# Four layer norms on one Trainium2 core: the spread of 1/sqrt(variance) by diagonal matrices replaced by a full-width variance and a power on GpSimd

## The edit

In `layer_norm` the variance of each chunk becomes one 128x512 matmul with the same averaging matrix, so that it stands on all 128 partitions. ScalarE adds eps while it copies the variances from PSUM to SBUF, GpSimd raises them in place to a tile of -0.5, and VectorE multiplies the centred chunk by the result. The identity, the diagonals, the ones, the second set of matmuls, the square root and the reciprocal are gone, and the two passes are one pipeline over the chunks, with the variances two chunks and the scaling three chunks behind. The bias is added to `res_t` by chunk instead of in one instruction.

```diff
--- before.py
+++ after.py
@@ -61,36 +61,27 @@
 
 def layer_norm(nc, stage, res_t, xn_t, avg_d, ident_d, bias_d):
 
-
-
-
-
-    LAG = 2
+    VAR_LAG, SCALE_LAG = 2, 3
     with ExitStack() as ctx:
         pl = Place(nc, ctx, stage)
         avg = pl.sb("avg", [P, P])
-        ident = pl.sb("ident", [P, P])
-        ones = pl.sb("ones", [P, P])
         bias = pl.sb("bias", [P, 1])
         sq = pl.sb("sq", [P, 4, BANK])
-        std = pl.sb("std", [P, NT])
-        diag = pl.sb("diag", [P, 4, 4, P])
+        std = pl.sb("std", [P, 4, BANK])
+        eps = pl.sb("eps", [P, 1])
+        power = pl.sb("power", [P, BANK])
         mean = pl.ps("mean", [P, 4, BANK])
-        var = pl.ps("var", [P, NT])
-        rstd = pl.ps("rstd", [P, 2, BANK])
+        var = pl.ps("var", [P, 4, BANK])
         const_in = pl.sem("const_in")
-        filled = pl.sem("filled")
         mean_full = pl.sem("mean_full")
         centred = pl.sem("centred")
         squared = pl.sem("squared")
         var_full = pl.sem("var_full")
-        eps_added = pl.sem("eps_added")
+        filled = pl.sem("filled")
+        shifted = pl.sem("shifted")
         rooted = pl.sem("rooted")
-        inverted = pl.sem("inverted")
-        spread = pl.sem("spread")
-        rstd_full = pl.sem("rstd_full")
         done = pl.sem("done")
-        CONSTS = 32 if bias_d is None else 48
+        CONSTS = 16 if bias_d is None else 32
 
         def chunk(c):
             return slice(c * BANK, (c + 1) * BANK)
@@ -99,7 +90,6 @@
             @block.sync
             def _(eng):
                 eng.dma_start(avg[:, :], avg_d).then_inc(const_in, 16)
-                eng.dma_start(ident[:, :], ident_d).then_inc(const_in, 16)
                 if bias_d is not None:
                     eng.dma_start(bias[:, :], bias_d).then_inc(const_in, 16)
                 eng.wait_ge(const_in, CONSTS)
@@ -107,63 +97,61 @@
             @block.tensor
             def _(eng):
                 eng.wait_ge(const_in, CONSTS)
-                for c in range(CH + LAG):
+                for step in range(CH + VAR_LAG):
+                    c = step
                     if c < CH:
                         if c >= 4:
                             eng.wait_ge(centred, c - 3)
                         eng.matmul(mean[:, c % 4, :], avg[:, :], res_t[:, chunk(c)], start=True, stop=True).then_inc(mean_full, 1)
-                    if c >= LAG:
-                        k = c - LAG
-                        eng.wait_ge(squared, k + 1)
-                        for t in range(4):
-                            mm = eng.matmul(var[:, 4 * k + t:4 * k + t + 1], sq[:, k % 4, t * P:(t + 1) * P], avg[:, 0:1],
-                                            start=True, stop=True)
-                        mm.then_inc(var_full, 1)
-                eng.wait_ge(filled, 1)
+                    c = step - VAR_LAG
+                    if c >= 0:
+                        eng.wait_ge(squared, c + 1)
+                        if c >= 4:
+                            eng.wait_ge(shifted, c - 3)
+                        eng.matmul(var[:, c % 4, :], avg[:, :], sq[:, c % 4, :], start=True, stop=True).then_inc(var_full, 1)
+
+            @block.scalar
+            def _(eng):
+                eng.wait_ge(filled, 2)
+                for step in range(CH + VAR_LAG):
+                    c = step
+                    if c < CH:
+                        eng.wait_ge(centred, c + 1)
+                        if c >= 4:
+                            eng.wait_ge(var_full, c - 3)
+                        eng.activation(sq[:, c % 4, :], xn_t[:, chunk(c)], ACT.Square).then_inc(squared, 1)
+                    c = step - VAR_LAG
+                    if c >= 0:
+                        eng.wait_ge(var_full, c + 1)
+                        if c >= 4:
+                            eng.wait_ge(done, c - 3)
+                        eng.activation(std[:, c % 4, :], var[:, c % 4, :], ACT.Identity, bias=eps[:, :]).then_inc(shifted, 1)
+
+            @block.vector
+            def _(eng):
+                eng.memset(eps[:, :], 1e-5).then_inc(filled, 1)
+                eng.memset(power[:, :], -0.5).then_inc(filled, 1)
+                for step in range(CH + SCALE_LAG):
+                    c = step
+                    if c < CH:
+                        eng.wait_ge(mean_full, c + 1)
+                        eng.tensor_tensor(xn_t[:, chunk(c)], res_t[:, chunk(c)], mean[:, c % 4, :], ALU.subtract).then_inc(centred, 1)
+                    c = step - SCALE_LAG
+                    if c >= 0:
+                        if bias_d is not None:
+                            if c == 0:
+                                eng.wait_ge(const_in, CONSTS)
+                            eng.wait_ge(centred, c + 1)
+                            eng.tensor_scalar(res_t[:, chunk(c)], res_t[:, chunk(c)], bias[:, 0:1], None, ALU.add)
+                        eng.wait_ge(rooted, c + 1)
+                        eng.tensor_tensor(xn_t[:, chunk(c)], xn_t[:, chunk(c)], std[:, c % 4, :], ALU.mult).then_inc(done, 1)
+
+            @block.gpsimd
+            def _(eng):
+                eng.wait_ge(filled, 2)
                 for c in range(CH):
-                    eng.wait_ge(spread, c + 1)
-                    if c >= 2:
-                        eng.wait_ge(done, c - 1)
-                    eng.matmul(rstd[:, c % 2, :], ones[:, :], diag[:, c % 4, :, :].rearrange("p a b -> p (a b)"),
-                               start=True, stop=True).then_inc(rstd_full, 1)
-
-            @block.scalar
-            def _(eng):
-                for c in range(CH):
-                    eng.wait_ge(centred, c + 1)
-                    if c >= 4:
-                        eng.wait_ge(var_full, c - 3)
-                    eng.activation(sq[:, c % 4, :], xn_t[:, chunk(c)], ACT.Square).then_inc(squared, 1)
-                eng.wait_ge(eps_added, 1)
-                eng.activation(std[:, :], std[:, :], ACT.Sqrt).then_inc(rooted, 1)
-
-            @block.vector
-            def _(eng):
-                eng.memset(ones[:, :], 1.0).then_inc(filled, 1)
-                for c in range(CH):
-                    eng.wait_ge(mean_full, c + 1)
-                    eng.tensor_tensor(xn_t[:, chunk(c)], res_t[:, chunk(c)], mean[:, c % 4, :], ALU.subtract).then_inc(centred, 1)
-                eng.wait_ge(var_full, CH)
-                eng.tensor_scalar(std[:, :], var[:, :], 1e-5, None, ALU.add).then_inc(eps_added, 1)
-                if bias_d is not None:
-                    eng.wait_ge(const_in, CONSTS)
-                    eng.wait_ge(centred, CH)
-                    eng.tensor_scalar(res_t[:, :], res_t[:, :], bias[:, 0:1], None, ALU.add)
-                eng.wait_ge(rooted, 1)
-                eng.reciprocal(std[:, :], std[:, :]).then_inc(inverted, 1)
-                for c in range(CH):
-                    eng.wait_ge(rstd_full, c + 1)
-                    eng.tensor_tensor(xn_t[:, chunk(c)], xn_t[:, chunk(c)], rstd[:, c % 2, :], ALU.mult).then_inc(done, 1)
-
-            @block.gpsimd
-            def _(eng):
-                eng.wait_ge(const_in, CONSTS)
-                eng.wait_ge(inverted, 1)
-                for c in range(CH):
-                    if c >= 4:
-                        eng.wait_ge(rstd_full, c - 3)
-                    eng.tensor_tensor(diag[:, c % 4, :, :], ident[:, :].unsqueeze(1).broadcast_to([P, 4, P]),
-                                      std[:, 4 * c:4 * c + 4].unsqueeze(2).broadcast_to([P, 4, P]), ALU.mult).then_inc(spread, 1)
+                    eng.wait_ge(shifted, c + 1)
+                    eng.tensor_tensor(std[:, c % 4, :], std[:, c % 4, :], power[:, :], ALU.pow).then_inc(rooted, 1)
 
         pl.close()
```

## The program it belongs to

```python
def _layernorm(x, axis=-1, eps=1e-05):
    m = jnp.mean(x, axis=axis, keepdims=True)
    v = jnp.var(x, axis=axis, keepdims=True)
    return (x - m) / jnp.sqrt(v + eps)
...
    x = L0_attn_x                       # (4, 1024, 128), f32
    xn = _layernorm(x, axis=-1)
    x = x + _L0_attn_ref(xn, ...) + _L0_ffn_ref(xn, ...)
    xn = _layernorm(x, axis=-1)
    x = x + _L1_attn_ref(xn, ...) + _L1_ffn_ref(xn, ...)
    xn = _layernorm(x, axis=-1)
    x = x + _L2_attn_ref(xn, ...) + _L2_ffn_ref(xn, ...)
    xn = _layernorm(x, axis=-1)
    x = x + _L3_attn_ref(xn, ...) + _L3_ffn_ref(xn, ...)
```

## The kernel as it stood

| | |
|---|---|
| median of 3 runs | 4787.5 us (4773.85 to 4804.36) |
| time of the profiled execution | 4790.42 us |
| its span | 4788.6 us |
| PE busy | 4101.9 us (86%) |
| DVE (VectorE) busy | 3475.5 us (73%) |
| ACT (ScalarE) busy | 2982.2 us (62%) |
| POOL (GpSimd) busy | 2361.6 us (49%) |
| mean granted TensorE clock | 0.928 |

### One profiled run, no edit

How to read it: one execution, slowest core, us unless ns; L and a number is a source line. 1 busy time by engine, 2 the same in 40 slices (tenths; PEclk the granted TensorE clock), 3 DMA queues, 4 the chain that set the end, 5 groups by cost and what they waited for, 6 DMA issues and landing times. The chain is left out here.

```text
span 4788.6 us, 88698 instructions
## 1 busy us (share of the span) xinstructions
PE 4101.9 (86%) x34698; PEld 2270.6 (47%) x34700; DVE 3475.5 (73%) x4781; ACT 2982.2 (62%) x4498; POOL 2361.6 (49%) x1443
## 2 busy tenths in 40 slices
PE   5999999999989799947767878786798768999998
PEld 2666666666666544421111211344677344434443
DVE  5888888888854477656768897554677537988988
ACT  2777777777773299814657677672565625565554
POOL 2888888888880033224020000450666435766665
PEclk7999999999999899956889999997999878999999
DMA  2221122222200011022010000330000223343343
GB/s 63 55 55 46 46 53 55 55 55 55 49 17 4 25 66 66 23 71 85 13 43 16 27 14 6 113 122 23 20 14 14 88 71 101 91 103 93 96 100 84
DMA packets 140989, 262.62 MB, mean 55 GB/s; under 512 B 24212, under 2 KB 74388, under 8 KB 138844
## 3 DMA queue, kind: packets, MB, share of 16 engines
q1 hardware_dynamic: 125156, 216.16, 16.8%
q0 software_dynamic: 15424, 40.89, 2.5%
HBM read 171.45 MB, written 49.76 MB: 46 GB/s over the span
## 5 line engine op out<-in xcount | busy, mean ns | idle before, releaser
L531 POOL TENSOR_TENSOR a_prob_low<-a_prob_whole,a_prob_high 128x1024 f16<-128x1024 f32 x512 | 1085.0, 2131 | 276.3 <-ACT a_prob_high L421 276.2
L505 DVE TENSOR_REDUCE a_part_max<-a_top 128x2 f32<-128x1024 f32 x512 | 626.0, 1223 | 218.8 <-PE a_top L332 212.7
L788 ACT ACTIVATE a_prob<-a_score 128x512 f32<-128x512 f32 x1024 | 533.7, 603 | 340.8 <-PE a_score L732 274.5
L418 ACT ACTIVATE a_prob_whole<-a_score 128x1024 f32<-128x1024 f32 x512 | 525.4, 1026 | 332.3 <-PE a_score L321 320.4
L821 DVE TENSOR_REDUCE a_part_max<-a_side 128x2 f32<-128x1024 f32 x512 | 596.0, 1218 | 156.3 <-PE a_side L703 117.0
L1976 POOL TENSOR_TENSOR m_scaled<-m_acted,m_gate 128x512 f32<-128x512 f32 x264 | 433.6, 1651 | 269.7 <-DVE m_acted L2094 201.4
L421 ACT ACTIVATE a_prob_high<-a_score 128x1024 f16<-128x1024 f32 x512 | 521.8, 1019 | 0.0
L320 PE MATMUL a_score<-a_qa,a_ka 128*128 128x256 f16 x2048 | 476.4, 273 | 0.0
L321 PE MATMUL a_score<-a_qb,a_kb 128*128 128x256 f16 x2048 | 476.1, 273 | 0.0
L387 PE MATMUL a_o_ps<-a_v,a_prob_high 128*128 128x65 f16 x4096 | 428.6, 193 | 6.2 <-POOL a_prob_low L531 3.4
L389 PE MATMUL a_o_ps<-a_v,a_prob_high 128*128 128x64 f16 x4096 | 427.4, 194 | 0.0
(11 more groups left out here) (439 smaller groups left out, 10421.2 us busy)
## 6 DMA issues: line engine op xcount, KB each, us to landing
m_gate<-gates SPq DMA_DIRECT2D x264, 256.0 KB, 5.0
a_ka<-a_nat_high_k SPq DMA_DIRECT2D x128, 128.0 KB, 2.4
e_gate<-gates SPq DMA_DIRECT2D x8, 2048.0 KB, 6.7
slots<-in_slots SPq DMA_DIRECT2D x19, 520.0 KB, 4.1
a_qa<-a_nat_high_q SPq DMA_DIRECT2D x64, 128.0 KB, 2.4
a_qa<-a_nat_low_q SPq DMA_DIRECT2D x64, 128.0 KB, 2.4
a_qb<-a_nat_high_q SPq DMA_DIRECT2D x64, 128.0 KB, 2.4
a_kb<-a_nat_low_k SPq DMA_DIRECT2D x64, 128.0 KB, 2.4
```

The costliest lines, as they stand in the source:

```text
L418: eng.activation(prob_whole[:, e % RING, :, :, :], score[:, e % 2, :, :, :], ACT.Exp, scale=scale)
L505: eng.tensor_reduce(part_max[:, i, c, :, qt % 4], top[:, :, :], AX.X, ALU.max).then_inc(max_done, 1)
L531: eng.tensor_tensor(prob_low[:, e % RING, :, :, :], prob_whole[:, e % RING, :, :, :], prob_high[:, e % RING, :, :, :], ALU.subtract).then_ ...
L788: eng.activation(prob[:, e % RING, h, :], score[:, step % SLOTS, :], ACT.Exp).then_inc(exp_done, 1)
```

## Forecast, written ahead of the run

POOL's eight powers in a row were taken to bound each layer norm: 9 us + 8 x 6.2 us = 59 us, 27 us more, about 110 us over four. Forecast 4900 us, range 4752 to 5230 us.

## On the chip

The kernel now needs 52.8% more time.

The kernel after the change takes 7315.09 us (median of 10 runs, 7301.03 to 7334.38) against 4785.87 us before (10 runs). The ratio is 1.528, with a 95% interval of 1.525 to 1.531: 2529 us longer.

The account below looks back on a forecast made before the run.

Parts of the forecast that it names:

- The cost of a power: One 128x512 power per chunk on POOL, estimated without a row at six multiplications, 6.2 us.
- break-even: In each layer norm, the cost of one power at which the change neither gains nor loses: 2.8 us.
- the upper end: Top of the forecast range, 5230 us; a power of 16 us would give about 5210 us.
- The rest of the sum: Per layer norm, beside eight powers: about 8 us before the first power and one multiplication after the last, about 9 us.
- The other side: Layer norms: if a power costs no more than two multiplications, TensorE sets the pace and the kernel ends near 4757 us.

## Afterwards

### Why the prediction was wrong

The main cause: GpSimd's power on 128x512 f32 values takes 82.14 us, 79 times its multiplication of the same shape (1.04 us), and the change puts eight of them in a row into each of four layer norms, on the path that sets the end. 32 x 82.14 us is 2628 us. With each power replaced by a multiplication of a constant tile of the same shape, and every wait of the change left as it is (the scaling by a token's own variance is then left out), the kernel takes 4746.16 us in place of 7315.09 us.

- **The cost of a power was the step that failed.** The prediction put it at six multiplications, 6.2 us, from the thought that a power is a logarithm, a product and an exponential. It is 82.14 us, 13 times as much. The direction was right (slower), by the mechanism that the prediction named, eight powers in a row on GpSimd, but it hung on the same estimate, which no row supported: 6.2 us lay above the break-even of 2.8 us. The forecast 110 us more became 2529 us, far outside the range to 5230 us. Even the upper end stood on a power of 16 us.
- **The rest of the sum held.** The prediction said: about 9 us plus eight powers per layer norm. With the measured power that is 9 + 657 = 666 us; the trace of the fourth layer norm has 665.3 us. What was mis-sized is one term, and the sum multiplied it by 32.
- **The break-even was low.** By the prediction's own sum a power could cost 2.8 us at most before the change lost. At the measured 0.160 us per column and 0.3 us per instruction, that pays for about 16 columns of the 512.
- **The other side was right as a mechanism, with one term too large.** The prediction said that with a cheap power TensorE would set the pace at 24 us per layer norm, 20 us of matmuls and 4 us of tail, and the kernel would end near 4757 us. With the multiplication in place of the power the fourth layer norm takes 21.7 us and the kernel 4746.16 us (against 4785.13 us before, ratio 0.9927, 0.9899 to 0.9955). The tail is 4.1 us, but the matmuls take 17.6 us: at the full granted clock (1.00) a matmul of two passes starts 0.86 us after the one before, where the prediction added up the durations of two passes to 1.2 to 1.35 us. The rows of successive passes overlap: each is 0.59 us long, and the next starts 0.43 us after it. (In the first 6 us of this layer norm the granted clock was 0.50.) So the one-pass arrangement itself is worth 39 us (21 to 48), and it was bought with 2569 us.
- **Whether the cost could have been a fixed one, or one of contention or of values, is settled.** A power of 128x256 takes 41.23 us and one of 128x32 takes 5.43 us; 8 partitions or 128, an exponent of 1 or a base of 1 change nothing. In the fourth layer norm VectorE works for less than 3 us beside each power and then idles for some 80 us, and all 32 powers of the kernel take 82.13 to 82.18 us. Why a column takes 0.160 us is not shown.
- **The change spent the power on copies.** Before, 4096 variances stood as 128x32 values, 32 columns per layer norm. After, the same 4096 values stand on every partition, 8 x 512 = 4096 columns. For an operation whose time goes by columns that is 128 times the work (657 us per layer norm against 5.45 us for one power of 128x32). The power alone, put into the kernel before on its 128x32 tile, cost 21 us in all (4806.61 against 4785.13 us, 9 to 32 us by the interval): still no gain over a square root of 0.23 us and a reciprocal of 0.35 us, but about a hundredth of the loss.

### To carry to other kernels

An operation that no row of the profile prices can be far from its neighbour on the same engine (79 times here): compute the price at which the change breaks even (here 2.8 us for one instruction), measure that one instruction first, and let the range say how little is known when it can't be measured. Where an operation's time follows the columns and not the partitions, as the power's does here, do it on the compact form of the data and spread the results afterwards. A one-pass arrangement of a layer norm can still pay (39 us here) if its root comes at about the cost of a multiplication.

### What the hardware showed beside this

VectorE's final multiplication, with both inputs in SBUF, takes 0.69 us when POOL is idle and about 1.75 us when it starts together with the next power. The timeline of the kernel after, in its first layer norm, where a power runs from 18.91 us for 82.16 us and the next follows at once:

```profile
19.15 1.31 DVE L145 TENSOR_SCALAR all_res_t<-all_res_t,n_bias 128x512 f32<-128x512 f32 x1
...
101.11 1.75 DVE L147 TENSOR_TENSOR all_xn_t<-all_xn_t,n_std 128x512 f32<-128x512 f32 x1 [80.64 <-POOL n_std L154]
102.78 0.67 DVE L138 TENSOR_TENSOR all_xn_t<-all_res_t,n_mean 128x512 f32<-128x512 f32 x1
103.38 0.47 DVE L145 TENSOR_SCALAR all_res_t<-all_res_t,n_bias 128x512 f32<-128x512 f32 x1
```

The bias addition takes 1.31 us when it starts 0.24 us into a power, and 0.47 us when it starts some 2 us into one. So VectorE is held up by about 1 us at the beginning of a power and not for its 82 us. In the kernel that ran powers of other shapes, the same multiplication starts 0.07 to 0.08 us into a power of 256 columns, one of 32 columns, and one of 512 columns on 8 partitions, which run for 41.23, 5.43 and 82.14 us:

```profile
5338.98 1.20 DVE L154 TENSOR_TENSOR all_xn_t<-all_xn_t,n_std 128x512 f32<-128x512 f32 x1 [83.01 <-POOL n_std L169]
...
5381.29 0.72 DVE L154 TENSOR_TENSOR all_xn_t<-all_xn_t,n_std 128x512 f32<-128x512 f32 x1 [40.52 <-POOL n_std L169]
...
5387.80 1.73 DVE L154 TENSOR_TENSOR all_xn_t<-all_xn_t,n_std 128x512 f32<-128x512 f32 x1 [5.18 <-POOL n_std L169]
```

Against the 0.69 us beside an idle POOL it is held up by 0.51, 0.03 and 1.04 us: the hold-up grows with the power's columns, and is as long with 8 partitions as with 128.

The Trainium skill's "SBUF — State Buffer", section "Who interferes with whom", would have the second instruction blocked until the first is done; for a power that VectorE finds running, the measurement differs, and it decides. In the other order, a power that starts behind a VectorE bias addition of 2.35 us, the power was 1.9 us longer (7.38 against 5.45 us), as that section of the Trainium skill has it. What POOL does at the beginning of a power that it doesn't do later is not shown. None of this lies on the path that sets the end of the kernel after, since each wait is over long before the next power is.
